# Segment sums of the message layer: fp32 products with fp32 one-hots in place of three bf16 parts

## The edit

The messages stay in fp32 (`h32`, now two buffers) and are multiplied with fp32 one-hots, in four slots, two of them new; these are written by eight compares with one scalar column each. ScalarE narrows them to bf16 for the transposes only. The split into bf16 parts is gone from both engines, and ScalarE's waits with it.

```diff
--- before.py
+++ after.py
@@ -1701,18 +1701,16 @@
 
         PH = 1
         v_link = sem("v_link")
-        names = "oh ea eaT eaTs ohT ohTs er ers pre hs relu hi sq rem mid lo msq".split()
+        names = "oh ohb ea eaT eaTs ohT ohTs er ers pre hs relu sq msq".split()
         q = {name: sem(f"q_{name}") for name in names}
         q_win = [sem("q_win0"), sem("q_win1")]
         q_pass, f_stat, f_deg = sem("q_pass"), sem("f_stat"), sem("f_deg")
         tabf = TAB[:, :, :].rearrange("p b f -> p (b f)")
         UF = U * F
-        h32, hrest, hsum = tabf[:, 0:UF], tabf[:, UF:2 * UF], big3[:, 0:UF]
+        h32, hsum = [tabf[:, r * UF:(r + 1) * UF] for r in range(2)], big3[:, 0:UF]
         sqbuf = [work[1 + r][:, 0:UF].rearrange("p (u f) -> p u f", f=F) for r in range(2)]
-
-        hp = [[tabf[:, 2 * UF:5 * UF].bitcast(bf16)[:, (3 * r + n) * UF:(3 * r + n + 1) * UF] for n in range(3)] for r in range(2)]
-        ohb = [oh[s % 2][:, :, :].rearrange("p u n -> p (u n)").bitcast(bf16)[:, (s // 2) * GE:(s // 2 + 1) * GE].rearrange("p (u n) -> p u n", n=P)
-               for s in range(4)]
+        oh32 = [oh[0], oh[1], *(tabf[:, 2 * UF + i * GE:2 * UF + (i + 1) * GE].rearrange("p (u n) -> p u n", n=P) for i in range(2))]
+        ohb = [tabf[:, 2 * UF + 2 * GE:2 * UF + 3 * GE].bitcast(bf16)[:, r * GE:(r + 1) * GE].rearrange("p (u n) -> p u n", n=P) for r in range(2)]
         ohT_sb = big2[:, :].bitcast(bf16)[:, 0:GE].rearrange("p (u e) -> p u e", e=P)
         ohT_ps = ps45[:, 0:4, :].rearrange("p b n -> p (b n)").bitcast(bf16).rearrange("p (u e) -> p u e", e=P)
         ea_ps = ps45[0:KE, 4, :].bitcast(bf16).rearrange("p (h e) -> p h e", h=2)
@@ -1775,16 +1773,15 @@
 
                     def messages(g, r):
                         wait("hs", g)
-                        wait("rem", g - 1)
-                        wait("sq", g - 1)
-                        wait("hi", g - 1)
-                        nc.scalar.activation(h32, hsum, ACT.Relu).then_inc(q["relu"], 1)
+                        eng.wait_ge(summed, (k + K * PH) * NG + g + 3)
+                        nc.scalar.activation(h32[r], hsum, ACT.Relu).then_inc(q["relu"], 1)
                         wait("relu", g)
-                        eng.wait_ge(summed, (k + K * PH) * NG + g + 3)
-                        nc.scalar.activation(hp[r][0], h32, ACT.Copy).then_inc(q["hi"], 1)
-                        nc.scalar.activation(flat(sqbuf[r]), h32, ACT.Square).then_inc(q["sq"], 1)
-                        wait("rem", g)
-                        nc.scalar.activation(hp[r][1], hrest, ACT.Copy).then_inc(q["mid"], 1)
+                        nc.scalar.activation(flat(sqbuf[r]), h32[r], ACT.Square).then_inc(q["sq"], 1)
+
+                    def narrow_hots(g, s):
+                        wait("oh", g)
+                        wait("ohT", g - 2)
+                        nc.scalar.activation(flat(ohb[s % 2]), flat(oh32[s]), ACT.Copy).then_inc(q["ohb"], 1)
 
                     def step(g, d, ahead=2):
                         r = d % 2
@@ -1792,12 +1789,14 @@
                             stage(g + 2, r)
                         messages(g, r)
                         if ahead == 2:
+                            narrow_hots(g + 2, (d + 2) % 4)
                             operands(g + 2, r)
                             features(g + 2, r)
 
                     for g in range(2):
                         stage(g, g)
                     for g in range(2):
+                        narrow_hots(g, g)
                         operands(g, g)
                         features(g, g)
                     with eng.Fori(0, NG // 4 - 1) as i:
@@ -1842,7 +1841,10 @@
                         r = s % 2
                         if not free:
                             eng.wait_ge(summed, (k + K * PH) * NG + (g + 1))
-                        one_hot(eng, ohb[s], g, iotak).then_inc(q["oh"], 1)
+                        for u in range(U):
+                            last = nc.vector.tensor_scalar(oh32[s][:, u, :], iotak[:, :], dstrel[:, bass.ds(g, 1), u:u + 1].rearrange("p a b -> p (a b)"),
+                                                           None, ALU.is_equal)
+                        last.then_inc(q["oh"], 1)
                         nc.vector.tensor_scalar(valid[s][:, :], w_all[:, bass.ds(g, 1), :].rearrange("p a u -> p (a u)"), 1.0, None, ALU.mult)
                         nc.vector.tensor_scalar(ea_st[r][:, :], ea6[:, bass.ds(g, 1), :].rearrange("p a c -> p (a c)"),
                                                 1.0, None, ALU.mult).then_inc(q["ea"], 1)
@@ -1866,25 +1868,13 @@
                         wait("msq", g - 1)
                         nc.vector.tensor_tensor(msq[:, :], msq[:, :], (ps6, ps7)[r][0:F, P:P + 1], ALU.add).then_inc(q["msq"], 1)
 
-                    def rest(g, r):
-                        wait("hi", g)
-                        wait("mid", g - 1)
-                        wait("lo", g - 1)
-                        nc.vector.tensor_tensor(hrest, h32, hp[r][0], ALU.subtract).then_inc(q["rem"], 1)
-
-                    def low(g, r):
-                        wait("mid", g)
-                        nc.vector.tensor_tensor(hp[r][2], hrest, hp[r][1], ALU.subtract).then_inc(q["lo"], 1)
-
                     def step(g, d, half, first=False, ahead=2):
                         r = d % 2
                         add_rows(g, r, half)
                         if ahead == 2:
                             hots(g + 2, (d + 2) % 4, free=first and d < 2)
-                        rest(g, r)
                         if not (first and d == 0):
                             accumulate_sums(g - 1, 1 - r)
-                        low(g, r)
                         if ahead == 2:
                             transposed(g + 2, r)
 
@@ -1918,10 +1908,10 @@
                         wait("eaTs", g - 1)
                         nc.tensor.transpose(ea_ps[:, 0, :], ea_st[r][:, 0:KE], identb[:, :])
                         nc.tensor.transpose(ea_ps[:, 1, :], ea_st[r][:, KE:2 * KE], identb[:, :]).then_inc(q["eaT"], 1)
-                        wait("oh", g)
+                        wait("ohb", g)
                         wait("ohTs", g - 1)
                         for u in range(U):
-                            last = nc.tensor.transpose(ohT_ps[:, u, :], ohb[s][:, u, :], identb[:, :])
+                            last = nc.tensor.transpose(ohT_ps[:, u, :], ohb[r][:, u, :], identb[:, :])
                         last.then_inc(q["ohT"], 1)
                         wait("eaTs", g)
                         wait("ers", g - 1)
@@ -1943,15 +1933,13 @@
 
                     def sums(g, s):
                         r = s % 2
-                        wait("lo", g)
+                        wait("relu", g)
                         wait("sq", g)
                         wait("msq", g - 2)
                         eng.wait_ge(acc_done, (k + K * PH) * NG + g + 1)
                         ps = (ps6, ps7)[r]
                         for u in range(U):
-                            for part in range(3):
-                                nc.tensor.matmul(ps[0:F, 0:P], hp[r][part][:, u * F:(u + 1) * F], ohb[s][:, u, :],
-                                                 start=(u == 0 and part == 0), stop=(u == U - 1 and part == 2))
+                            nc.tensor.matmul(ps[0:F, 0:P], h32[r][:, u * F:(u + 1) * F], oh32[s][:, u, :], start=(u == 0), stop=(u == U - 1))
                         for u in range(U):
                             last = nc.tensor.matmul(ps[0:F, P:P + 1], sqbuf[r][:, u, :], valid[s][:, u:u + 1],
                                                     start=(u == 0), stop=(u == U - 1))
```

## The program it belongs to

```python
def _mlp(h, W, b, gamma, beta):
    h = jax.nn.relu(h @ W + b)
    mu = jnp.mean(h, axis=0)
    var = jnp.mean(jnp.square(h - mu), axis=0)
    return gamma * (h - mu) * jax.lax.rsqrt(var + EPS) + beta
node_feat = _mlp(x, W_node, b_node, g_node, beta_node)
edge_feat = _mlp(edge_attr, W_edge, b_edge, g_edge, beta_edge)
row, col = (edge_index[0], edge_index[1])
message = jnp.concatenate([x[row], x[col], edge_feat], axis=1)
message = _mlp(message, W_msg, b_msg, g_msg, beta_msg)
agg = jax.ops.segment_sum(message, col, num_segments=node_feat.shape[0])
return agg + node_feat
```

## The kernel as it stood

| | |
|---|---|
| profiled execution | 5739.16 us, span 5737.4 us |
| mean granted TensorE clock | 0.731 |
| PE busy | 3757.8 us (65%) |
| PEld busy | 3290.4 us (57%) |
| DVE busy | 1956.6 us (34%) |
| ACT busy | 1288.7 us (22%) |
| POOL busy | 3043.8 us (53%) |

### Its profile

One profiled execution on the slowest core, in us unless ns is written; L12 is line 12 of the kernel. 1 busy time (PEld: TensorE's weight loads), 2 busy tenths in 40 slices (PEclk: granted clock), 3 DMA queues, 4 the chain that ended last, 5 costly groups with the idle time before them and its releaser, 6 DMA issues. The chain is left out here.

```text
span 5737.4 us, 76364 instructions
## 1 busy us (share of the span) xinstructions
PE 3757.8 (65%) x26789; PEld 3290.4 (57%) x26789; DVE 1956.6 (34%) x4491; ACT 1288.7 (22%) x2124; POOL 3043.8 (53%) x2933
## 2 busy tenths in 40 slices
PE   4688888677758876876334444444567777777776
PEld 3466656566657775776333333333466676667666
DVE  6455554122322231224222222222533333333334
ACT  2333332000000000000222222222433333333333
POOL 1454552555466556653556666666056655555652
PEclk9899988788778887887555655556666666666765
DMA  2233333455445554554111111111211111111111
GB/s 74 87 127 123 129 127 117 148 187 182 153 147 189 181 167 154 185 176 157 26 30 32 33 33 32 32 32 31 64 34 33 34 33 31 32 32 32 34 31 29
DMA packets 194422, 503.61 MB, mean 88 GB/s; under 512 B 78523, under 2 KB 124859, under 8 KB 170299
## 3 DMA queue, kind: packets, MB, share of 16 engines
q1 hardware_dynamic: 104124, 334.21, 16.0%
q0 software_dynamic: 90112, 166.90, 11.8%
HBM read 397.36 MB, written 103.56 MB: 87 GB/s over the span
## 5 line engine op out<-in xcount | busy, mean ns | idle before, releaser
L627 POOL DMA_INDIRECT work_all<-parts_dram,idx_all x1120 | 1186.6, 1059 | 904.5 <-PE ps L1050 527.8
L1129 PE MATMUL ps<-arena 128*120 128x288 bf16 x9016 | 1371.8, 303 | 193.7 <-issue 144.8
L1129 PEld LDWEIGHTS ps<-arena 128*120 128x120 bf16 x9016 | 1199.4, 142 | 370.1 <-issue 214.7
L1729 POOL DMA_INDIRECT arena<-table,idx_st x832 | 887.9, 1067 | 720.3 <-ACT idx_st L1764 465.3
L1233 POOL DMA_INDIRECT arena<-table,idx_st x832 | 791.4, 951 | 530.2 <-issue 251.1
L822 DVE TENSOR_REDUCE spare<-ps 120x96 f32<-120x288 f32 (+1 forms) x324 | 147.2, 454 | 1344.8 <-PE ps L1129 628.4
L1463 PE MATMUL ps<-arena 128*96 128x128 f32 x1664 | 361.7, 409 | 347.4 <-DMA arena<-table,idx_st 312.1
L1463 PEld LDWEIGHTS ps<-arena 128*96 128x96 f32 x1664 | 336.5, 270 | 366.7 <-issue 286.6
L1938 PE MATMUL ps<-M,arena 96*128 96x96 f32 x1664 | 473.2, 374 | 98.8 <-issue 86.9
L475 DVE TENSOR_TENSOR aggX<-aggX,ps 96x128 f32 x208 | 59.0, 284 | 1316.1 <-remote 1061.2
L993 PE MATMUL ps<-arena,spare 128*128 128x500 bf16 x1104 | 355.5, 410 | 131.5 <-DVE arena L793 109.7
(11 more groups left out here) (332 smaller groups left out, 4865.9 us busy)
## 6 DMA issues: line engine op xcount, KB each, us to landing
arena<-blocks_dram SPq DMA_DIRECT2D x138, 1500.0 KB
blocks_dram<-arena SPq DMA_DIRECT2D x46, 1500.0 KB, 5.4
arena<-table,idx_st POOLq DMA_INDIRECT x1664
work_all<-parts_dram,idx_all POOLq DMA_INDIRECT x1120
parts_dram<-arena SPq DMA_DIRECT2D x28, 504.0 KB, 3.1
arena<-qtable SPq DMA_DIRECT2D x104, 72.0 KB
ea_dram<-arena SPq DMA_DIRECT2D x1, 4992.0 KB, 14.2
arena<-ea_dram SPq DMA_DIRECT2D x1, 4992.0 KB
```

The lines of the kernel that those rows point to most:

```text
L627: eng.indirect_dma_start(out=gat_rows[kk % 3][:, u, :], out_offset=None, in_=parts_dram[:, :], in_offset=bass.IndirectOffsetOnAxis(ap=idx_ ...
L1129: last = nc.tensor.matmul(apply_ps[n % 2][0:w, :], blk[m % 3][:, b, 0:w], Hs[:, b, :], start=b == 0, stop=b == NB - 1)
L1729: eng.indirect_dma_start(out=rows[r][:, u, :], out_offset=None, in_=table[:, :], in_offset=bass.IndirectOffsetOnAxis(ap=idx_st[r][:, u:u + ...
```

## Forecast, written ahead of the run

The prediction took TensorE to bound the message layer. Its terms, +47 us for fp32 products, -22 us for issue gaps and -13 us for faster gathers, were summed to +12 us, giving 5755 us, range 5650 to 5850.

## On the chip

The kernel now needs 1.8% more time.

The changed kernel takes 5839.85 us (median of 9 runs, 5829.65 to 5861.51) against 5736.48 us for the kernel before beside it (10 runs); the ratio is 1.0183, with an interval from 1.0162 to 1.0203. That is about 103 us, or 1.0 us for each of the 104 groups.

A forecast was written before the change was run, and what follows sets the result against it.

The forecast's parts named there:

- TensorE sets the pace: Message layer: TensorE's groups follow each other every 14.3 us and bound it; GpSimd, the next, needs about 11 us.
- Fp32 products cost 0.45 us a group, +47 us: Message-layer TensorE: 8 fp32 products replacing 24 bf16 ones cost about 0.6 us more at low clock, 0.2 us at high.
- Fewer instructions take a twelfth of the issue gaps, -22 us: TensorE's idle before variance products and preactivation, some 2.6 us a group, shrinks with 8 pairs fewer of about 98.
- Without subtractions the gathers are faster, -13 us: GpSimd's message-layer gathers, 1.07 us against 0.95 us in the edge pass without subtractions; may help where TensorE waits for rows.
- The way to the other side: Closed issue gaps keep TensorE at high clock longer; 1 us less a group gives about 5640 us; chance of faster 0.37.

## Afterwards

### Why the prediction was wrong about the path, though its range held the time

The prediction was 5755 us, with a range from 5650 to 5850 us and 0.41 for slower; the kernel took 5839.85 us. The time is in the range, at its edge, and the sum was +12 us where +103 us were measured. That the range held it is luck: the term that turned out largest isn't in the sum, and the path in it is the wrong one.

**The main cause.** In the message layer a group's time is GpSimd's eight gathers plus a turnaround, and the removed subtractions of VectorE had, without meaning to, kept the two overlapped. With them gone the gathers run undisturbed, 9.8 us a group instead of 10.8 us, but TensorE's preactivation and transposes reach ScalarE, VectorE and SyncE in nearly every group only some 1.9 us after the last gather's end, whereas before about half of the groups got them earlier. Row addition, edge features and index copy then stand between two groups of gathers: idle time of 5.5 us a group instead of 3.5 us. Minus 1.0 us, plus 2.0 us: a group takes 1.05 us more, 109 us over 104 groups. Shown by runs: with two subtractions on scratch data put back into the changed kernel it took 5684.82 us against 5814.32 us for the changed kernel on the same chip, and the groups whose row addition starts only after the next group's gathers have ended fell from 102 to 21 of 102; with a pause of GpSimd in the middle of each group's gathers, and no other change, 5602.32 us; and the kernel before with nothing but the split left out was 1.1% slower than before (0.4 to 1.8%), at 14.91 us a group. So by these traces, which are of two chips, about 0.6 us of the 1.05 us come with the split and about 0.4 us with the fp32 products.

**"TensorE sets the pace."** This step failed. It compared TensorE's 14.3 us a group, which were its period and not its work (10.5 us busy), with GpSimd's 11 us, and took GpSimd for hidden. With six gathers instead of eight in the changed kernel, all of TensorE's work unchanged, it fell to 0.971 times before: there the gathers are on the path in full. In the kernel before the same wasn't tried. TensorE is a close second: with six gathers its rows fill all of the 13.7 us of a group wherever its granted clock was at most 0.55.

**"Fp32 products cost 0.45 us a group, +47 us."** As work they cost three times that, 3.5 us a group against 2.07 us, since in 72 of 103 groups the clock was at its low level while they ran, and there they took 3.66 us; the one group at the high level took 1.95 us. The forecast had 3.38 us and an estimate of 1.7 us, and a bit over half of the groups low. As time the size was about right: with 24 bf16 products put back into the changed kernel a group took 14.94 us instead of 15.36 us, 0.4 us or some 44 us less. That comparison is across two chips, and the whole-kernel ratios, 1.0141 and 1.0183, have intervals that overlap.

**"Fewer instructions take a twelfth of the issue gaps, -22 us."** The gaps did go, from 75.5 and 106.2 us before the variance and preactivation products to 0 and 1 us. No time was won: TensorE now stands 251.4 us before the edge products and 132.8 us before the one-hots' transposes. A gap of an engine that waits for the same event anyway only changes its place.

**"Without subtractions the gathers are faster, -13 us."** The gathers did become faster, 0.945 us instead of 1.067 us. The sign of the effect was wrong, and this is the step that cost most: leaving out the split alone made the kernel 1.1% slower, some 60 us, with the gathers at 0.946 us each.

**The way to the other side,** more of the high clock as the gaps close, didn't come: the layer's mean granted clock was 0.672 before and 0.671 after, the same mix of its two levels of 1.2 GHz (0.5) and 2.4 GHz (1.0).

By the Trainium skill, "SBUF — State Buffer", section "SBUF: two separate sides", under "Who interferes with whom", VectorE and GpSimd share a pair of ports as an exclusive lock, and a VectorE instruction with two SBUF inputs contends with a GpSimd instruction that reads SBUF; it adds that `tensor_tensor` was not seen to stall a DMA. The trace agrees with the first and differs in the second, and the measurement decides: in the run with the two subtractions, which are `tensor_tensor` with both inputs in SBUF, a gather that began at 4914.38 us, 0.54 us before a subtraction ended, took 1.37 us instead of 0.94 us, and all 97 gathers over 1.2 us overlap one. The measured times add that being held up can be worth more than it costs. By the Trainium skill, "Perfetto Trace Analysis", section "Per-instruction lifecycle: what the profiler-reported window actually captures", the end of a TensorE instruction is an estimate, and the update of its semaphore lies behind it and outside the shown window. The trace agrees: TensorE's rows end at 4936.08 us where ScalarE, waiting for nothing else, is let go at 4940.7 us. So it isn't shown either whether TensorE was really done at the end of its rows.

What stays open is why the preactivation and the transposes aren't seen until a group's gathers are done, while the sums, which end in the first 3.8 us of the gathers, are seen within 0.5 us in 98 of 98 groups. By the trace's records of semaphores the preactivation's update comes 0.6 us (median) after the rows of the last gather have landed. A pause of GpSimd, or VectorE work that holds a gather up, brings results through earlier, and not only during the break: in the run with the subtractions the transposes are taken while gathers follow each other at 1.25 us, and the edge products behind them are still late in 88 of 98 groups. The runs don't show by what path. Moving the index copy ahead of the edge features, which would shorten the turnaround itself, wasn't tried.

### What to carry to other kernels

Before taking an engine for hidden, add its work in one period to the turnaround that starts its next one, and see whether the sum is the period: here 9.8 + 5.5 us were the 15.3 us of a group, while TensorE looked busier. Look at when waiting engines really start, not at where the producer's row ends; a wait that the page of the profile calls "remote" within one core is a sign that the two differ. And time the removal of side work by itself: work on an engine that bounds nothing can be what keeps two others from falling into step.

### What was unexpected of the hardware

- While GpSimd issued eight gathers at a pitch of 1.25 us, TensorE's preactivation and transposes became visible to three engines at once, some 1.9 us after the last gather ended, in 95 of 98 groups looked at; ScalarE got the transposes of the edge attributes 1.5 to 7.6 us after the end that the trace shows for them. The sums, which end in the first 3.8 us of the gathers, were visible within 0.5 us in all 98.
- Two VectorE subtractions of 0.95 us each, added to a group and read by nobody, made the kernel 2.2% faster (5684.82 against 5814.32 us); a wait of GpSimd of 2.4 us in each group made it 3.6% faster (5602.32 us).
- The same kernel before took 5736, 5667 and 5721 us on the chips of the three comparisons, 1.2% apart, which is nearly the size of the effect: a ratio from one chip can't be set beside a time from another.
